# Slot lists of a mixture of experts: the products of the one-hots move from VectorE to GpSimd

### Which function is being tuned?

```python
logits = jnp.einsum('bsd,de->bse', xn, Wr) + br
top_vals, top_idx = jax.lax.top_k(logits, K)            # K = 2
w = jax.nn.softmax(top_vals, axis=-1)
w_full = jnp.einsum('bsk,bske->bse', w, jax.nn.one_hot(top_idx, E, dtype=w.dtype))
for e in range(E):                                      # E = 8
    h = jax.nn.gelu(jnp.einsum('bsd,dh->bsh', xn, W1[e]) + b1[e], approximate=False)
    y_e = jnp.einsum('bsh,hd->bsd', h, W2[e]) + b2[e]
    y = y + y_e * w_full[..., e, None]
```

### What was edited?

The two products of a batch go from VectorE to GpSimd, behind its stores. GpSimd waits for the two one-hots of the batch, and from batch 2 on also for TensorE's reading of batch g-2. TensorE waits for the one-hots and for the products. VectorE's wait for its own `tile_hot` is gone, and its wait for the batch g-2 stays ahead of `lane_hot`. The buffers stay two.

```diff
+        TOKENS = 3
@@ GpSimd, behind store_rows
+            pool.wait_ge(token_ok, TOKENS)
+            for g in range(KT // BATCH):
+                pool.wait_ge(list_ok, 2 * g + 2)
+                if g >= 2:
+                    pool.wait_ge(list_read, g - 1)
+                for v, value in enumerate((token, wgt[:].rearrange("p k t -> p (k t)"))):
+                    pool.tensor_tensor(tile_val[0:NP, g % 2, :, v], tile_hot[0:NP, g % 2],
+                                       value[0:NP, BATCH * g:BATCH * g + BATCH].unsqueeze(2)
+                                       .broadcast_to([NP, BATCH, SLOT_TILES]), ALU.mult).then_inc(token_ok, 1)
@@ TensorE
             for g in range(KT // BATCH):
-                pe.wait_ge(list_ok, 3 * (g + 1))
+                pe.wait_ge(list_ok, 2 * (g + 1))
+                pe.wait_ge(token_ok, TOKENS + 2 * (g + 1))
@@ VectorE
-            dve.wait_ge(token_ok, 3)
-            wgt_m = wgt[:].rearrange("p k t -> p (k t)")
+            st.join()
+            dve.wait_ge(token_ok, TOKENS)
             for g in range(KT // BATCH):
                 if g >= 2:
                     dve.wait_ge(list_read, g - 1)
...
-                step(dve.tensor_tensor(tile_hot[R, g % 2], wide(slot_t, SLOT_TILES),
-                                       iota[R, 0:SLOT_TILES].unsqueeze(1).broadcast_to([NP, BATCH, SLOT_TILES]),
-                                       ALU.is_equal))
-                for v, value in enumerate((token, wgt_m)):
-                    dve.tensor_tensor(tile_val[R, g % 2, :, v], tile_hot[R, g % 2], wide(value, SLOT_TILES), ALU.mult)                       .then_inc(list_ok, 1)
+                dve.tensor_tensor(tile_hot[R, g % 2], wide(slot_t, SLOT_TILES),
+                                  iota[R, 0:SLOT_TILES].unsqueeze(1).broadcast_to([NP, BATCH, SLOT_TILES]),
+                                  ALU.is_equal).then_inc(list_ok, 1)
```

### Where does the old version spend its time?

One profiled execution on the slowest core, in us unless ns is written; L12 is line 12 of the kernel. 1 busy time (PEld: TensorE's weight loads), 2 busy tenths in 40 slices (PEclk: granted clock), 3 DMA queues, 4 the chain that ended last, 5 costly groups with the idle time before them and its releaser, 6 DMA issues.

```text
span 1448.8 us, 31995 instructions
## 1 busy us (share of the span) xinstructions
PE 1287.7 (89%) x8639; PEld 1106.6 (76%) x8640; DVE 1158.8 (80%) x2784; ACT 897.1 (62%) x1796; POOL 860.8 (59%) x960
## 2 busy tenths in 40 slices
PE   2688899996999999999999999999988846999990
PEld 1467778786888888888888888888875645888890
DVE  5999878725999999999999999999963688666662
ACT  0866544514777777777777777777753444666660
POOL 2187773035887777777777777777700013777761
PEclk7579999996999999999999999999999978999995
DMA  3921100021333333333333333333650162444448
GB/s 117 184 45 41 33 13 22 1 67 58 105 104 95 96 97 91 97 96 95 102 98 98 91 97 96 95 95 95 89 180 0 44 251 66 77 74 72 75 59 280
DMA packets 69786, 129.87 MB, mean 90 GB/s; under 512 B 22626, under 2 KB 43424, under 8 KB 69095
## 3 DMA queue, kind: packets, MB, share of 16 engines
q0 software_dynamic: 35408, 74.18, 21.7%
q1 hardware_dynamic: 33538, 51.70, 12.4%
q10 hardware_dynamic: 780, 3.24, 0.6%
HBM read 103.71 MB, written 25.22 MB: 89 GB/s over the span
## 4 chain that ended last, share of the span: by engine, by line
PE 33%; DVE 27%; issue 18%; ACT 11%; DVEq 6%; DMA 3%; ACTq 1%; POOLq 0%; SPq 0%
DVE msg_t L1744 9%; ACT msg1T_hi_t L1339 8%; PE ps L840 4%; DVEq L1722 3%; DVE place_val_t L1587 3%; PE ps L1178 2%; DVE agg_t L1722 2%; DVE est L1739 2%; PE ps L1207 2%; PE ps L1209 2%; PE ps L1208 2%; PE ps L1179 2%; PE ps L1180 2%; PE ps L1110 2%; DVE lane_hot_e_t L1582 2%
## 5 line engine op out<-in xcount | busy, mean ns | idle before, releaser
L763 POOL DMA_INDIRECT msg_t<-dst_table,stage_idx x424 | 413.0, 974 | 122.0 <-issue 120.5
L1358 ACT ACTIVATE msg_t<-msg_t 128x512 f32<-128x512 f32 x212 | 134.2, 633 | 186.5 <-DVE msg_t L1744 186.5
L1052 PE MATMUL ps<-w_hi_t,msg1T_hi_t 128*128 128x256 f32 x848 | 239.4, 304 | 0.0
L1346 ACT ACTIVATE msg1n_t<-msg_t,nw_b,nw_y 128x256 f32<-128x256 f32 x424 | 229.2, 590 | 0.0
L1053 PE MATMUL ps<-w_lo_t,msg1T_hi_t 128*128 128x256 f32 x848 | 221.6, 283 | 0.0
L1079 PE MATMUL ps<-msg_t,hot_t 128*125 128x256 f32 x848 | 217.5, 378 | 0.0
L1731 DVE SCALAR_TENSOR_TENSOR msg1T_lo_t<-ps,msg1T_hi_t 128x512 fp32r<-128x512 f32 x212 | 146.7, 692 | 49.7 <-ACT msg1T_hi_t L1339 48.2
L1722 DVE TENSOR_TENSOR agg_t<-agg_t,ps 125x256 f32 x424 | 175.1, 413 | 7.6 <-PE ps L1079 3.4
L1057 PE MATMUL ps<-w_hi_t,msg1T_lo_t 128*128 128x256 f32 x848 | 170.9, 283 | 0.0
L1053 PEld LDWEIGHTS ps<-w_lo_t,msg1T_hi_t 128*128 128x128 f32 x848 | 163.0, 192 | 0.0
L1052 PEld LDWEIGHTS ps<-w_hi_t,msg1T_hi_t 128*128 128x128 f32 x848 | 161.7, 191 | 0.0
(11 more groups left out here) (373 smaller groups left out, 3054.0 us busy)
## 6 DMA issues: line engine op xcount, KB each, us to landing
near_rows<-row_list SPq DMA_DIRECT2D x42, 320.0 KB, 3.4
w_sb_t<-in_L_ffn_W_dram SPq DMA_DIRECT2D x16, 512.0 KB, 8.5
msg_t<-dst_table,stage_idx POOLq DMA_INDIRECT x424, 2.8
res_t<-in_x_dram SPq DMA_DIRECT2D x1, 3125.0 KB
total<-zero_chunks_t SPq DMA_DIRECT2D x1, 3125.0 KB, 31.4
dst_table<-dst_stage SPq DMA_DIRECT2D x25, 125.0 KB
xm_table<-xm_t POOLq DMA_DIRECT2D x5, 625.0 KB, 7.5
sum_a_t<-total SPq DMA_DIRECT2D x5, 625.0 KB, 10.8
```

What stands on the lines that cost most here:

```text
L763: pool.indirect_dma_start(out=msg1[:, k, j, :], out_offset=None, in_=dst_table, in_offset=bass.IndirectOffsetOnAxis(stage_idx[:, G * k + j ...
L1052: pe.matmul(o[j], part(msg1T_hi, j, c), w2_hi[:, c, :], start=(c == 0), stop=False)
L1346: m = A(msg1n[:, (kl + 1) % 2, j, :], msg1[:, kk, j, :], ACT.Identity, bias=nw_b[:, kk, j:j + 1], scale=nw_y[:, kk, j:j + 1])
```

### How long did it take before?

| | |
|---|---|
| median of 3 runs | 1447.96 us (1445.35 to 1448.18) |
| profiled execution's own time | 1450.55 us |
| its span | 1448.8 us |
| busy share of PE, DVE, ACT, POOL | 89%, 80%, 62%, 59% |
| slot lists, first operation of VectorE to the start of TensorE's last batch | 1181.74 to 1202.02 us |
| granted TensorE clock, 1181.7 to 1188.4 us | 0.56 |
| granted TensorE clock, 1188.4 to 1202.0 us | 1.00 |

### Did it help?

Change in run time: +0.58%.

| | before | after |
|---|---|---|
| median | 1448.07 us | 1456.8 us (1452.89 to 1461.63) |
| profiled execution's own time / its span | 1450.55 / 1448.8 us | 1456.41 / 1454.7 us |
| stage: first `lane_hot` to `from_row` | 1181.74 to 1203.6, 21.9 us | 1180.23 to 1208.99, 28.8 us |
| from `from_row` to the end of the span | 245.2 us | 245.7 us |
| granted TensorE clock over the stage | 0.87 | 0.60 |

The change made the kernel slower: 1.0058 times the time before, 95% interval 1.0041 to 1.0075, which is 6 to 11 us. The stage of the slot lists grew by 6.9 us in the profiled runs and what lies behind it kept its length, so the difference is in these ten batches. The stage began 1.5 us earlier in the profiled run after; in the six profiled runs of this case it begins between 1179.2 and 1185.1 us, ahead of nearly everything that was changed.

The account below looks back on a forecast made before the run. The two-buffer loop through three engines was to set the pace: 2.5 to 3 us over nine steps, 0.9 us start, 0.5 us clock, together 4 to 4.5 us, some tenths back. Forecast 1452.3 us, range 1448.5 to 1458.

Parts of the forecast that it names:

- The loop: VectorE, GpSimd and TensorE in turn over two buffers: 4.5 us for two batches, 2.25 us each, 0.3 us more than before.
- a line through two other sizes: GpSimd's products: 207 ns for 4 elements and 2537 ns for 1024 give 0.84 us for 280, 1.7 us a batch.
- a side case (1.05 us a product): GpSimd slowed while VectorE runs, 1.05 us a product: the kernel 6 to 8 us slower.
- the low clock for the first two batches only: TensorE's first two batches at the low clock, 2.5 us a batch, now in the loop: about 0.5 us.
- a clock that stays low: TensorE's clock stays low as it idles more: the kernel 6 to 8 us slower.
- The start: The first batch reaches TensorE at 1184.7 where it was 1183.83: another 0.9 us.
- All of the stage is on the path: The slot-list stage's whole added time, 4 to 4.5 us less some tenths, is passed on to the gathers and experts.
- the tenths that were to come back: After the batches, VectorE makes the tiles' expert numbers earlier: some tenths of a us come back.

### Why was the prediction right in its direction and in the loop, and where it missed?

**The main cause.** The change laid each batch over three engines while the tiles kept two buffers: VectorE made the one-hots, GpSimd the products, TensorE the sums, and VectorE began the next batch in a buffer only when TensorE was through. So no engine set the pace, but a closed loop of all three. The profile after shows it as VectorE waiting for TensorE ahead of eight of the ten batches, 12.1 us in all, where it had waited once for 0.63 us. With a third buffer as the only edit the stage fell from 28.8 to 23.2 us and the kernel from 1.0058 to 1.0017 times the time before; the granted clock of the stage rose with it from 0.60 to 0.80, so that the 5.6 us are the loop and what it does to TensorE's clock. What makes the loop dear is what lies in it: at the high clock it took 4.05 us for two batches, 2.03 us each against the 1.94 us of the kernel before at that clock, when VectorE and GpSimd did not slow each other; with that slowing 4.64 us; and in the changed kernel, mostly at the low clock, a step was 2.66 us. The loop was forecast, and costed at 4.5 us for two batches against the measured 4.64 us.

**Right total by luck, wrong parts in the products.** The prediction took 0.84 us for a product on GpSimd, off a line through two other sizes, and had a slowing of GpSimd beside VectorE only as a side case (1.05 us a product). Alone a product takes 0.65 us (starts 0.61 us apart), so the line was 0.2 us too high. But beside a VectorE operation that reads two tiles of SBUF it took 0.85 to 1.24 us; this is what is called the port here, as the two engines took turns with no semaphore between them. The two errors nearly cancelled: 1.85 us for both products in a loop at the high clock, against 1.7 us forecast. When VectorE read its column numbers from PSUM, so that one input was left in SBUF, the pair took 1.27 us and the loop 4.05 us, and the stage fell from 28.8 to 25.0 us. Of these 3.8 us, 0.7 us are in the start and 3.1 us from TensorE's fifth batch on. Up to there, at the low clock, a loop took 5.16 us in both kernels, so there the port cost nothing. Behind the fifth batch the port had made TensorE wait 1.63 us in the changed kernel, and its clock fell; with the column numbers in PSUM the wait was 0.79 us, and the clock stayed high. That the longer wait is what lowered the clock is likely but not shown. With a third buffer as well, it was 18.3 us, shorter than the 21.9 us before, and the kernel stood at 0.9988 times the time before (0.9971 to 1.0006), which is no gain shown. So the move itself has no cost left once the loop and the port are out of the way, and neither of the two edits alone brings that.

Which operations slow each other in the traces agrees with the Trainium skill, "SBUF — State Buffer", section "SBUF: two separate sides": a pair of ports shared by VectorE and GpSimd is an exclusive lock for the whole instruction, taken also by a VectorE operation with two SBUF inputs against a GpSimd operation that reads SBUF. Here a `tile_hot` beside a product took 0.90 us in place of 0.44 us, and 0.43 us once an input lay in PSUM. The whole instruction is a little more than was measured: with three buffers, where both engines always had work, a batch took 2.01 us and not the 2.56 us of the four undisturbed lengths (0.82 + 0.44 + 2 x 0.65). For the undisturbed product the Trainium skill, "GPSIMD Engine Reference", section 3.1, has about 2.6 cycles an element at 1.2 GHz; an estimate from that is 0.61 us for 280 elements, and the starts in the trace are 0.61 us apart.

**The step that failed: TensorE's clock.** The prediction had the low clock for the first two batches only, worth 0.5 us, and left a clock that stays low to a side case, 6 to 8 us slower. That side case came true: the low clock cost some 3 us. The granted clock over the stage fell from 0.87 to 0.60, that is, from mostly 2.4 GHz to mostly 1.2 GHz; two batches took 4.6 to 4.8 us in one row where they take 2.7 us at the high clock. It rose for one batch in the middle, was low again at the next, behind a wait of 1.63 us, and rose once more for the last. A batch of TensorE lies in the loop, so its longer time lengthens each round: nine steps of 2.66 us and not 2.32 us, half the loop at the high clock, make 3 us of the 6.9 us by which the stage grew. With matmuls that only fill TensorE's waits the clock was 0.98 from the third batch on and each loop 4.64 us; the kernel stood at 1.0036 times the time before. Its interval overlaps that of the changed kernel, so that the 3 us rest on the timelines and not on the times.

**The start** was forecast to be 0.9 us later and was 1.3 us later (3.40 us from the first one-hot to TensorE, 2.09 us before). The port is in this again: with the column numbers in PSUM it was 2.75 us, 0.7 us later than before.

**All of the stage is on the path**, as forecast: from the row numbers to the end the two profiled runs took 245.2 and 245.7 us. Of the tenths that were to come back as VectorE makes the tiles' expert numbers earlier, the traces show 0.1 us: from the end of the last batch to the row numbers it was 0.20 us before and 0.10 us after. The forecast time, 1452.3 us, came out 4.5 us too low, and the measured 1456.8 us lies near the upper end of its range (1448.5 to 1458). Of what is missing, 2.5 us are the clock (3 us, of which 0.5 us had been forecast) and 0.4 us the start. The rest, some 1.6 us, wasn't located: the medians differ by 8.7 us and the stages of the two profiled runs by 6.9 us, which lies within the uncertainty of the times (6 to 11 us).

### What carries over to other kernels?

When a step of a pipeline is moved to another engine, count the loop and not the engines: a buffer is free again only after every engine that it passes, so the pace can't be better than the length of the whole chain divided by the number of buffers. Here that was 4.64 us by 2 at the high clock, though no engine needed more than about 1.9 us a batch. With three buffers it would have been 1.55 us, and another limit showed, 2.01 us a batch, as VectorE and GpSimd took turns. Before VectorE and GpSimd are set to work side by side, look at where the inputs lie: with one of VectorE's two inputs in PSUM the same operations no longer slowed each other.

A wait put into a stage of TensorE may cost twice, once as the wait and once by a lower clock of the matmuls behind it; here the clock of the stage fell from 0.87 to 0.60. Look at the granted clock of that stage in both profiles.

### What had not been expected of the hardware

- VectorE's `tensor_tensor` and GpSimd's took turns though both were plain f32 operations: 0.90 us for 0.44 us and 1.23 us for 0.65 us, without any semaphore between them. An input in PSUM ended it, at no cost to these operations (0.82 and 0.43 us as from SBUF), for one copy of 0.29 us.
- TensorE's clock did not simply rise once. In the changed kernel it was 0.63 in the first half of the stage (1183.6 to 1196.9 us) and 0.53 in the second, while in the same kernel with the column numbers in PSUM it was 0.52 up to 1192.2 us and 1.00 behind, with TensorE still idle for some 0.7 us a batch. The two went apart behind the fifth batch, where TensorE had waited 1.63 us in the one and 0.79 us in the other. Each was profiled once, so whether this wait decides it, or chance, stays open.
